# Score products placed between the two halves' value products in causal attention, and a split modulation load

## The edit

The first score product of step `n` moves between the value products of half 0 and half 1; for steps without value products it stays behind the maxima. The load `wmod_in` is split: layer 0's vectors 2 to 5 get a group of their own ahead of layers 1 to 3. The six products of layer 1 move behind the layer 0 attention and wait for VectorE's `mods_made`, with the count of products awaited by VectorE raised from 4 to 5. Counts of zero products change in several places.

```diff
-    ... "a0 0": 8,  "a0 2": 8, "ln1.2 mean 0": 16, ...
+    ... "a0 0": 12,  "a0 2": 8, "ln1.2 mean 0": 4, ...
-    ... "f3 eq": 14, ...
+    ... "f3 eq": 20, ...
+    "a0 1": 4,
+    "att8 3 scores 1": 4,
...
-            loaded(pe, "wmod_in")
-            mod_pe(pe, [0, 1], 2)
+            loaded(pe, "gates0_in")
+            mod_pe(pe, [0], 2)
             warm("a0 1")
...
-            mod_dve(dve, [1, 2, 3], 4, 2)
+            mod_dve(dve, [1, 2, 3], 5, 2)
...
-        FILLS = {(8, 25): 4, (8, 33): 4}
+        FILLS = {(8, 25): 4, (8, 33): 4, (8, 7, 0): 2, (8, 7, 1): 2, (8, 8, 0): 3, (8, 8, 1): 2}
...
+            def first_scores(n):
+
+                p = n // 4
+                if n % 4 == 0:
+                    warm(f"att{width} {n} stacks")
+                    if p < 2:
+                        pe.wait_ge(sem("att_stD"), a + units_of(width))
+                        pe.wait_ge(sem("att_stA"), 3 * a + (units_of(width) if p == 0 else 2 * BUILT[width] - units_of(width)))
+                    pairs_loaded(pe, width, p)
+                scores(n, 0)
...
                     for half in range(2):
+                        if causal and half == 1 and n < steps:
+                            first_scores(n)
                         c = value_at(width, p, half, j)
                         i = nc.tensor.matmul(ps[PV_BANK][64 * half:64 * half + 64, o:T], values[:, c:c + 64], exps[:, ring(v).start + half, o:T],
...
                 if n < steps:
-
-                    p, i = n // 4, n % 4
-                    ...
-                    scores(n, 0)
+                    if not causal or v is None:
+                        first_scores(n)
                     if not causal:
                         scores(n, 1)
...
             a0_pe(pe)
+            loaded(pe, "wmod_in")
+            pe.wait_ge(sem("mods_made"), 1)
+            mod_pe(pe, [1])
             ln_pe(pe, 1, 2, X, "ln_x1", 1)
...
-            "wmod_in": [(wmod[:, 0, 256:768], d["wmod"][:, 0, 256:768]), (wmod[:, 1:4], d["wmod"][:, 1:4])],
+            "gates0_in": [(wmod[:, 0, 256:768], d["wmod"][:, 0, 256:768])],
+            "wmod_in": [(wmod[:, 1:4], d["wmod"][:, 1:4])],
```

## What the kernel has to compute

```python
# layer 0 attention
Q, K = elu(x @ Wq + bq) + 1, elu(x @ Wk + bk) + 1
KV = einsum('nshd,nshv->nhdv', K, v_scaled)
Z = 1.0 / (einsum('nlhd,nhd->nlh', Q, K.sum(axis=1)) + EPS)
out = einsum('nlhd,nhdv,nlh->nlhv', Q, KV, Z) * v_len
# layer 2 attention
causal = jnp.tril(jnp.ones((T, T), dtype=bool))
attn = jnp.where(causal[None, None], attn, -jnp.inf)
out = softmax(attn) @ v
```

## Baseline

| what | value |
|---|---|
| median of 3 runs | 334.25 us |
| the profiled execution, its own time | 335.02 us |
| its span, slowest core (core 5) | 333.3 us |
| spans of the eight cores | 329.4 to 333.3 us |
| mean granted TensorE clock, core 5 / the others | 0.985 / 0.988 to 0.994 |
| TensorE busy (matmul) | 309.7 us, 93% |
| VectorE / ScalarE / GpSimd busy | 57% / 45% / 13% |
| chain that ended last, by engine | TensorE 70%, VectorE 17%, ScalarE 6%, issue 4% |
| line 1435 (value products) on that chain | 10% |
| line 1395 (score products) on that chain | 4% |
| line 1591 (row maxima) on that chain | 3% |

### Profiler output for the unedited kernel

The page is one execution under the profiler, slowest core; times in us unless marked ns, Lnnn a source line. Parts: engine busy times, 40 slices in busy tenths (PEclk is TensorE's granted clock), DMA queues, the critical chain, the costliest instruction groups (busy, mean ns, idle before and its releaser), DMA issues.

```text
span 333.3 us, 5931 instructions; the slowest of 8 cores (329.4 to 333.3 us)
## 1 busy us (share of the span) xinstructions
PE 309.7 (93%) x2354; PEld 176.7 (53%) x2354; DVE 191.5 (57%) x514; ACT 150.4 (45%) x259; POOL 42.1 (13%) x103
## 2 busy tenths in 40 slices
PE   6999999999899988889899999999989999999996
PEld 4777688377674454223335634446533222867673
DVE  0645745486576768676742467643578740356843
ACT  2413163265344373566875344223745686231140
POOL 8100001300000007243342000000030000000000
PEclk9979999999999999799999999999999999999979
DMA  6999019300063035700000300000453000000000
GB/s 138 324 312 275 3 52 271 121 22 4 4 189 119 2 81 137 163 0 1 2 1 2 126 0 0 2 0 1 92 131 95 0 2 1 0 2 0 3 0 31
DMA packets 14510, 22.56 MB, mean 68 GB/s; under 512 B 3815, under 2 KB 12105, under 8 KB 13770
## 3 DMA queue, kind: packets, MB, share of 16 engines
q1 hardware_dynamic: 14192, 22.04, 23.6%
q10 hardware_dynamic: 290, 0.14, 0.2%
HBM read 18.77 MB, written 4.46 MB: 70 GB/s over the span
## 4 chain that ended last, share of the span: by engine, by line
PE 70%; DVE 17%; ACT 6%; issue 4%; DMA 1%; POOL 1%; DVEq 0%; ACTq 0%; POOLq 0%
PE banks L1435 10%; PE banks L400 9%; PE banks L1395 4%; PE banks L420 3%; DVE banks L1591 3%; PE banks L1415 3%; PE banks L424 2%; PE banks L1673 2%; PE banks L1674 2%; DVE small L1594 2%; DMA const<-in_const 1%; ACT rstd L437 1%; PE banks L597 1%; PE banks L1127 1%; PE banks L571 1%
## 5 line engine op out<-in xcount | busy, mean ns | idle before, releaser
L400 PE MATMUL banks<-zerosb_wide,zerosb 128*128 128x256 bf16 x444 | 63.6, 285 | 1.7 <-POOL zerosb_wide L2439 1.3
L400 PEld LDWEIGHTS banks<-zerosb_wide,zerosb 128*128 128x128 bf16 x444 | 43.5, 103 | 17.7 <-issue 7.0
L1505 ACT ACTIVATE wide<-banks 128x1024 f32<-128x1024 f32 (+3 forms) x48 | 38.5, 811 | 10.2 <-PE banks L1415 9.3
L1435 PE MATMUL banks<-wide 128*64 128x512 f32 (+3 forms) x192 | 41.4, 521 | 0.0
L1591 DVE CUSTOM_DVE_ANT_0 banks<-banks,const 128x128 f32<-128x128 f32 (+3 forms) x64 | 30.3, 515 | 13.4 <-PE banks L1395 12.7
L1395 PE MATMUL banks<-tiles 128*128 128x512 bf16 (+4 forms) x96 | 27.1, 333 | 5.8 <-DVE small L1591 3.9
L1594 DVE TENSOR_REDUCE small<-banks 128x1 f32<-128x512 f32 x32 | 20.4, 685 | 5.5 <-PE banks L1395 5.3
L1395 PEld LDWEIGHTS banks<-tiles 64*128 64x128 bf16 (+1 forms) x96 | 7.8, 94 | 29.4 <-DVE small L1591 13.5
L1415 PE MATMUL banks<-tiles 128*128 128x512 bf16 (+4 forms) x96 | 22.2, 330 | 0.8 <-ACT tiles L1516 0.7
L434 ACT ACTIVATE sq<-banks 128x256 f32<-128x256 f32 x18 | 6.9, 385 | 30.9 <-PE banks L420 30.6
L1435 PEld LDWEIGHTS banks<-wide 128*64 128x64 f32 x192 | 10.1, 136 | 14.1 <-issue 10.5
(11 more groups left out here) (484 smaller groups left out, 557.4 us busy)
## 6 DMA issues: line engine op xcount, KB each, us to landing
tiles<-image SPq DMA_DIRECT2D x20, 128.0 KB, 3.9
f<-in_L_ffn_f SPq DMA_DIRECT2D x1, 2048.0 KB, 15.9
f<-in_f_down SPq DMA_DIRECT2D x1, 2048.0 KB, 21.5
turned<-in_f_turned SPq DMA_DIRECT2D x1, 1728.0 KB, 9.3
wide<-in_wmod SPq DMA_DIRECT2D x1, 1152.0 KB, 9.3
f<-in_stack_const SPq DMA_DIRECT2D x1, 1152.0 KB, 11.7
wide<-in_mask SPq DMA_DIRECT2D x1, 1024.0 KB, 6.3
image<-tiles SPq DMA_DIRECT2D x4, 192.0 KB, 3.3
```

Source lines behind the costliest of these rows:

```text
L400: nc.tensor.matmul(ps[place["bank"]][:, 0:256], zerosb[:], zerosb_wide[:], start=True, stop=True)
L1435: i = nc.tensor.matmul(ps[PV_BANK][64 * half:64 * half + 64, o:T], values[:, c:c + 64], exps[:, ring(v).start + half, o:T], start=v % (ste ...
L1505: nc.scalar.activation(exps[:, ring(t), o:T], banks[:, t_banks(t), o:T], ACT.Exp).then_inc(sem("att_exp"), 1)
```

## Expected

TensorE was taken to bound the causal attention. Per pair, 1.8 us plus 0.3 minus 0.59 of waits, net about 1.5, over 5.75 pairs gave plus 8.5 us, 7 to 7.5 kept: 341.5 us, range 331 to 345.

## Measured

Run time went up by 4.2%.

| | before | after |
|---|---|---|
| median | 334.13 us (333.69 to 336.0, 4 runs) | 349.05 us (347.23 to 349.98, 4 runs) |
| ratio of times, 95% interval | 1 | 1.0418 [1.038, 1.0457] |
| span of the profiled execution, slowest core | 333.3 us (core 5) | 347.0 us (core 6) |
| its own time | 335.02 us | 348.93 us |
| TensorE busy | 309.7 us | 326.9 us |

What follows compares the result with a forecast made beforehand.

Steps and rivals of the forecast that it cites:

- 1.72 us instead of 1.01: Causal attention value products, 512 columns: half 1 starts only after half 0 and the scores, 1.72 us instead of 1.01.
- about 2.5 x 0.71 = 1.8 us more: Causal attention: parted value products over a head pair's 1280 columns, 2.5 times the 512, cost about 1.8 us more.
- 7 to 7.5 of its 8.5 us: Whole causal attention: plus 8.5 us, of which 7 to 7.5 kept because 1.01 us already holds some switching time.
- the lost overlap with the transposed scores: Causal attention: first score product no longer starts with the transposed scores, 0.05 to 0.1 us a step, 0.3 a pair.
- 0.59 us of waits that go: Causal attention: TensorE's waits for VectorE's row maxima, 0.35 + 0.24 us a head pair, set against the added costs.
- 5.75 pairs, steps 9 to 31: Causal attention: steps 9 to 31 have the new order, counted as 5.75 head pairs at net about 1.5 us each.
- The prediction's strongest rival: Causal attention: column halves queue separately and still overlap; 3.4 us back, about 331 us; faster by over 1% given 0.18.
- At most 0.1 us comes back: Layer 0: moving layer 1's 6 products off TensorE gains at most 0.1 us, since the outer product follows VectorE's K tile.

## Looking back

### Why the prediction had the direction right and the size wrong

The prediction was 341.5 us with a range of 331 to 345 us; measured were 349.05 us, outside the range, a ratio of 1.0418 [1.038, 1.0457].

**The main cause.** The value products of the two halves write different column halves of TensorE's array and ran side by side: 1.01 us for both at 512 columns. The score product writes all 128 columns, and with it between them they ran one after the other, 1.01 and 1.00 us. With this move alone the old kernel took 348.51 us, 13.6 us more than its 334.9; with the move alone taken out of the changed kernel, 333.45 us, a ratio of 0.9954 [0.9926, 0.9982] to before. It does not matter that it is a score product: a product of zeros over all 128 columns in that place gave 348.95 us with all scores left where they were. Nor does just any product part the halves: one of the same 128 moving columns in half 0's own 64 output columns gave 1.0006 [0.9977, 1.0035]. This one also had the tiling of the value products (128 rows by 64 columns), and the products that parted the halves another (64 by 128), so whether the columns or the change of tiling does it is not shown. The Trainium skill, in "TensorEngine Tiling (Array Packing)", section Key Properties, states that different tiles can load weights and multiply in parallel, and that changing the tiling mode drains the engine. The traces agree, with 1.01 us for both halves, or for each when a product of another tiling stands between.

**The step that failed.** The prediction said "1.72 us instead of 1.01", "about 2.5 x 0.71 = 1.8 us more" a head pair. It priced a half that stands alone at 0.86 us, from a product in the middle of a run of like products. But a lone half costs 1.01 us, as much as both did together. Over the four column counts of a pair:

| columns | both halves side by side | one after the other |
|---|---|---|
| 512 | 1.01 | 1.01 + 1.00 |
| 384 | 0.80 | 0.79 + 0.80 |
| 256 | 0.58 | 0.57 + 0.58 |
| 128 | 0.37 | 0.36 + 0.36 |
| sum, us | 2.76 | 5.47 |

So the term is 2.71 us and not 1.8. The trace of before had the right price: in layer 1, a single f32 product of 512 columns with 64 output columns, with products of zeros ahead of it and behind it.

```profile
58.92 1.07 PE L701 MATMUL banks<-hp,dw 128*64 128x512 f32 x2 [0.19 <-DVE hp L452]
59.92 0.61 PE L404 MATMUL banks<-zerosb_wide,zerosb 128*128 128x256 bf16 x4
```

It holds TensorE for 59.92 - 58.92 = 1.00 us. The prediction then made the error larger by keeping only 7 to 7.5 of its 8.5 us, "since some of the switching time is in the 1.01 already". That is so, but the separated order pays the fixed part, about 0.15 us, once for each half, and this was to be added, not taken off. Nor does the fixed part shrink with the columns. The trace of before shows this at the end of the causal attention, where the value products of all four column counts follow each other with nothing between: the first starts at 177.24 us and the next other product at 179.55. So both halves take 2.31 us there, and not the 2.76 us of four steps apart: 0.45 us less, three times 0.15.

**The terms that held, and a miscount.** The prediction set an estimated 0.3 us a pair for the lost overlap with the transposed scores against 0.59 us of waits that go: -0.29 us together. Measured: a pair grew by 8.25 - 5.80 = 2.45 us, 2.71 of it in the value products, so the rest is -0.26 us; the two were not measured apart. The prediction counted 5.75 pairs, steps 9 to 31. But step 25 has no value products, so 22 steps have the new order, 5.5 pairs: the kernel with one product of zeros added in each of these steps ran 2376 matmuls, and before 2354. 5.5 x 2.45 = 13.5 us, and the causal attention grew by 13.6 us between its first score products and its last four value steps. That these agree so closely is in part luck. From 138 to 142 us the granted clock was 0.74 before and 1.00 after, and the first value products start 10.52 us behind the first score products before and 11.33 us after.

**The other side.** The prediction's strongest rival was that the column halves queue on their own. They do for a product of their own tiling: half 1 did not wait for the product of zeros in half 0's own columns, 0.91 us behind the first piece. It did not save the change, since half 1 did wait for the products over all 128 columns, 1.16 us behind half 0 with the one of zeros.

**Layer 0.** "At most 0.1 us comes back" there was wrong. With the score product put back and the rest of the change kept, the outer product of K and V starts at 17.24 us, before at 17.27, as forecast; but it holds TensorE for 0.99 us and not 1.86, and the next normalisation starts at 23.21 us and not 24.56. The granted clock from 10 to 20 us is 1.00 there and 0.86 before; before, it fell behind a run of 20 one-column products and was 0.50 from 18 to 20 us, the lower of its two levels (1.2 GHz of 2.4). That is 1.35 us on these cores; the clock between 50 and 60 us is lower with the edits kept, 0.66 against 1.00, and the first score product of causal attention starts at 126.78 us against 125.80. In the times the kept edits together gain about 0.5%, the ratio of 0.9954. Which of them does it, the split load, the later products or the zero products, was not separated.

### What to carry to other kernels

Before moving an instruction into a gap between two others, ask whether those two run at the same time. Here two products in different column tiles of TensorE (64 of its 128 output columns each) took as long together as one of them alone, and a product over all columns between them cost a second full pass: 2.71 us a pair of heads, to cover waits of 0.59. The product that went between them at no cost was in the column tile of one of them and had their tiling. Price a product by a row where it stands in like company: alone between other products, not inside a run of its kind.

### What the runs showed of the hardware

With a product of zeros put between the halves' value products, in half 0's own 64 columns, half 1 did not wait for it, though half 1 comes later in kernel.py: of the four pieces of the two f32 products the first started at 151.20 and the last two at 151.68, and the product of zeros at 152.11. By the order of kernel.py the column halves thus took products out of order against each other; the order of the compiled program is not in the record. The 1.01 us for four pieces, of about 0.43 us each in a run of their kind, fits that.

An f32 product of 512 columns cost 0.86 us in a run of its kind over the full array. In 64 output columns it cost 1.00 to 1.01 us alone, between score products (64 rows by 128 columns) as between products of zeros (128 by 128). What makes up these 0.15 us was not separated.
